# Q and K projected for both batches at once in seven block products, and kept in DRAM

### Which function is being tuned?

```python
def reference(...):
    # attention block
    q = hidden_states @ Wq + bq            # x: 2 x 512 x 512, Wq: 512 x 4096
    k = hidden_states @ Wk + bk
    v = hidden_states @ Wv + bv
    q = rms_norm(q, gq)                    # over all 4096 columns
    k = rms_norm(k, gk)
    q, k, v = (t.reshape(B, S, 32, 128).transpose(0, 2, 1, 3) for t in (q, k, v))
    attn = softmax(einsum('bhqd,bhkd->bhqk', q, k) / sqrt(128))
    out = einsum('bhqk,bhkd->bhqd', attn, v).transpose(0, 2, 1, 3).reshape(B, S, 4096)
    x = layernorm(x + out @ Wo + bo)
    # feed-forward block, each weight with a low-rank addition
    gate, up = matmul_lora(x, gate_w, ...), matmul_lora(x, up_w, ...)
    x = layernorm(x + matmul_lora(silu(gate) * up, down_w, ...))
    return x
```

### Which lines change?

K and Q are projected for both batches together, before any attention. For a pair of heads, the weight slab is seen as 2 x 2 blocks (head x half of the contraction), x transposed as 2 x 2 blocks (half of the contraction x batch). Seven products of blocks or of sums of blocks take the place of eight: four sums of weight blocks per slab (`combine`), and four sums of x blocks, made once at the start (`x_sum`). The results are put together from the products by VectorE and ScalarE, partly by accumulating in one PSUM bank that is read between products. There are 32 periods, one for each pair of heads and kind, with 42 matmuls each. ScalarE, and no longer VectorE, makes the high parts of the weights. Each result is stored to a DRAM scratch `kq_dram`; attention loads K and Q of each head from it, two buffers each (`kbuf`, `qbuf`). Four squares per period are still added on GpSimd. Q is scaled by `gqk` when it is split for attention. Batch 1's attention follows batch 0's merge directly, and batch 0's layer norm is interleaved with its start; the norm's rows have a region of their own (`res_a`). The diff, cut to its core:

```diff
+            xc_hi = sa("xc_hi", [P, 10, S], F32R)
+            xc_lo = sa("xc_lo", [P, 10, S], F32R)
+            acc = sa("acc", [P, 4, S])
+            kbuf = sa("kbuf", [P, 2, S])
+            qbuf = sa("qbuf", [P, 2, S])
+            xst = sa("xst", [P, KC, S])
+            os = sa("os", [P, HEADS, S])
...
+            def load_slab(n, w_v, p, r):
+                if not isinstance(n, int) or n > 1:
+                    sp.wait_ge(ws_a, 2 * (n - 1))
+                sp.dma_start(ws_stage[r][:, :, :], w_v[:, :, bass.ds(p * W2, W2)]).then_inc(slab_in[r], 16)
+            def store_c(j, n, r, kind, p):
+                sp.wait_ge((c11_ready, c21_ready, c12_ready, c22_ready)[j], n + 1)
+                sp.dma_start(kq_dram[kind, j // 2, bass.ds(2 * p + j % 2, 1), :, :].rearrange("a p n -> p (a n)"),
+                             c_out[r][:, (0, 1, 2, 3)[j], :]).then_inc(c_stored[j][r], 16)
+            def load_k(b, hh, e):
+                sp.dma_start(kbuf[:, e, :], kq_dram[0, b, bass.ds(hh, 1), :, :].rearrange("a p n -> p (a n)"))\
+                    .then_inc(k_in[e], 16)
...
+            def add_square(j, n, kind):
+                pool.wait_ge(squared[j], n + 1)
+                last = (JC21, JC11, JC22, JC12)[j]
+                m = {JC11: n, JC21: n + 1, JC22: n, JC12: n + 1}[j]
+                if not isinstance(m, int) or m > 0:
+                    pool.wait_ge(added[last], m)
+                total = acc[:, 2 * kind + j // 2, :]
+                nc.gpsimd.tensor_tensor(total, total, slots[:, 4 + j, :], ALU.add).then_inc(added[j], 1)
...
+            def period(kind, p, before2, before):
+                n = PAIRS * kind + p
+                if before2 is not None:
+                    add_square(JC12, n - 2, before2)
+                if before is not None:
+                    add_square(JC21, n - 1, before)
+                add_square(JC11, n, kind)
+                if before is not None:
+                    add_square(JC22, n - 1, before)
...
+            def p1_evict(n, i, r, kind, p):
+                act.wait_ge(p1_done, n + 1)
+                stored(JC11, i, r)
+                at = 4 * p + kind
+                nc.scalar.activation(c_out[r][:, JC11, :], bank[A_BANK[r]][:, :], ACT.Identity,
+                                     bias=b_kq[:, bass.ds(at, 1)]).then_inc(p1_out, 1)
...
+            def square(j, n, r):
+                act.wait_ge((c11_ready, c21_ready, c12_ready, c22_ready)[j], n + 1)
+                if not isinstance(n, int) or n > 0:
+                    act.wait_ge(added[j], n)
+                nc.scalar.activation(slots[:, 4 + j, :], c_out[r][:, j, :], ACT.Square).then_inc(squared[j], 1)
+            def qk_high(hh, e, i, pair):
+                act.wait_ge((k_in, q_in)[i][e], 16 * (pair + 1))
+                if i:
+                    nc.scalar.activation(qk_hi[e][:, 0, :], qbuf[:, e, :], ACT.Identity, scale=gqk[:, bass.ds(hh, 1)])\
+                        .then_inc(qk_hi_ready, 1)
+                else:
+                    nc.scalar.activation(qk_hi[e][:, 1, :], kbuf[:, e, :], ACT.Copy).then_inc(qk_hi_ready, 1)
...
+            def x_sum(s, in0, in1):
+                nc.vector.tensor_tensor(traw[:, s, :, :], in0, in1, ALU.subtract).then_inc(t_ready, 1)
+            def xb_low(j, src, dst, hi, n):
+                dve.wait_ge(xb_hi, n)
+                nc.vector.tensor_tensor(dst, src, f(hi), ALU.subtract).then_inc(xb_ready[j], 1)
+            def combine(n, i, r):
+                a11, a12 = ws_stage[r][:, 0:2, 0:P], ws_stage[r][:, 2:4, 0:P]
+                a21, a22 = ws_stage[r][:, 0:2, P:W2], ws_stage[r][:, 2:4, P:W2]
+                s2, s4, s1, s3 = (comb[r][:, s, :, :] for s in range(4))
+                if not isinstance(n, int) or n > 1:
+                    dve.wait_ge(ws_s13, n - 1)
+                dve.wait_ge(slab_in[r], 16 * (i + 1))
+                nc.vector.tensor_tensor(s1, a21, a22, ALU.add).then_inc(combined, 1)
+                nc.vector.tensor_tensor(s3, a11, a21, ALU.subtract).then_inc(combined, 1)
+                dve.wait_ge(combined, 4 * n + 1)
+                nc.vector.tensor_tensor(s2, s1, a11, ALU.subtract).then_inc(combined, 1)
+                dve.wait_ge(combined, 4 * n + 3)
+                nc.vector.tensor_tensor(s4, a12, s2, ALU.subtract).then_inc(combined, 1)
+            def low_a(n, r):
+                dve.wait_ge(ws_hi_a, 2 * n + 1)
+                nc.vector.tensor_tensor(ws_lo[r][:, 0:4, :], ws_stage[r][:, :, 0:P], f(ws_hi[r][:, 0:4, :]),
+                                        ALU.subtract).then_inc(ws_a, 1)
...
+            def low_s13(n, r):
+                dve.wait_ge(ws_hi_s13, n + 1)
+                nc.vector.tensor_tensor(ws_lo[r][:, 10:14, :], comb[r][:, 2:4, :, :].rearrange("p s k n -> p (s k) n"),
+                                        f(ws_hi[r][:, 10:14, :]), ALU.subtract).then_inc(ws_s13, 1)
+            def u2_add(n, r):
+                dve.wait_ge(p6_done, n + 1)
+                dve.wait_ge(p3_out, n + 1)
+                nc.vector.tensor_tensor(u_buf[r][:, :], bank[A_BANK[r]][:, :], u_buf[r][:, :], ALU.add).then_inc(u2_part, 1)
+            def c21_add(n, r):
+                dve.wait_ge(p7_done, n + 1)
+                dve.wait_ge(p4_out, n + 1)
+                out_ = c_out[r][:, JC21, :]
+                nc.vector.tensor_tensor(out_, bank[A_BANK[r]][:, :], out_, ALU.add).then_inc(c21_ready, 1)
+            def u3_sub(n, r):
+                dve.wait_ge(u2_part, n + 1)
+                nc.vector.tensor_tensor(u_buf[r][:, :], u_buf[r][:, :], bank[A_BANK[r]][:, :], ALU.subtract)\
+                    .then_inc(u3_part, 1)
+            def c11_add(n, r):
+                dve.wait_ge(p2_done, n + 1)
+                dve.wait_ge(p1_out, n + 1)
+                out_ = c_out[r][:, JC11, :]
+                nc.vector.tensor_tensor(out_, bank[B_BANK][:, :], out_, ALU.add).then_inc(c11_ready, 1)
+            def c12_add(n, i, r):
+                dve.wait_ge(p5_done, n + 1)
+                dve.wait_ge(u3_part, n + 1)
+                if not isinstance(n, int) or n > 1:
+                    dve.wait_ge(c_stored[JC12][r], 16 * i)
+                    dve.wait_ge(squared[JC12], n - 1)
+                nc.vector.tensor_tensor(c_out[r][:, JC12, :], bank[A_BANK[r]][:, :], u_buf[r][:, :], ALU.add)\
+                    .then_inc(c12_ready, 1)
+            def period(kind, p, r, before, following, first=(), second=(), third=()):
+                n = PAIRS * kind + p
+                if before is not None:
+                    u2_add(n - 1, 1 - r)
+                if following is not None:
+                    combine(n + 1, *following)
+                low_s13(n, r)
+                if following is not None:
+                    low_a(n + 1, following[1])
+                for work in first:
+                    work()
+                if before is not None:
+                    c21_add(n - 1, 1 - r)
+                    u3_sub(n - 1, 1 - r)
+                if following is not None:
+                    low_a22(n + 1, following[1])
+                    low_s24(n + 1, following[1])
+                for work in second:
+                    work()
+                c11_add(n, r)
+                if before is not None:
+                    c12_add(n - 1, before, 1 - r)
+                for work in third:
+                    work()
...
+            combine(0, 0, 0)
+            low_a(0, 0)
+            xb_low(0, xraw[:, 0, :, :], xT_lo[:, 2:4, :], xT_hi[:, 2:4, :], 1)
+            dve.wait_ge(xb_in[1], 16)
+            dve.wait_ge(xb_in[2], 16)
+            x_sum(0, xraw[:, 2, :, :], xraw[:, 1, :, :])
+            dve.wait_ge(xb_in[3], 16)
+            dve.wait_ge(t_ready, 1)
+            x_sum(1, xraw[:, 3, :, :], traw[:, 0, :, :])
+            dve.wait_ge(xb_in[0], 16)
+            dve.wait_ge(t_ready, 2)
+            x_sum(2, xraw[:, 0, :, :], traw[:, 1, :, :])
+            low_a22(0, 0)
+            low_s24(0, 0)
+            x_sum(3, xraw[:, 3, :, :], xraw[:, 2, :, :])
+            for j, s in ((1, 2), (2, 1), (3, 3), (4, 0)):
+                xb_low(2 + j, traw[:, s, :, :], xc_lo[:, 2 * j:2 * j + 2, :], xc_hi[:, 2 * j:2 * j + 2, :], 3 + j)
...
+                    dve.wait_ge(oT_used, (HEADS - 1) * b - 1)
+                    split_slab(0, use0(b, "attend"))
+                    add, stats, invert, apply = norm_parts(res_a, 0, 0, M_BANK, merged, res_ready)
+                    for c in range(TC):
+                        add(c)
+                    q_low(h0, 0, 0)
+                    for c in range(TC):
+                        stats(c)
+                    for c in range(TC):
+                        scale_scores(h0, 0, c, FIRST_S[b])
+                    for c in range(TC):
+                        invert(c)
+                    for half in range(2):
+                        normalise(h0, 0, half)
+                    for c in range(TC):
+                        apply(c)
+                    v_low(PAIRS * b, 0)
```

(197 more changed lines are left out.)

530 lines of the change are left out of this document (335 added, 195 removed).

### Where does the old version spend its time?

One profiled execution on the slowest core, in us unless ns is written; L12 is line 12 of the kernel. 1 busy time (PEld: TensorE's weight loads), 2 busy tenths in 40 slices (PEclk: granted clock), 3 DMA queues, 4 the chain that ended last, 5 costly groups with the idle time before them and its releaser, 6 DMA issues.

```text
span 1397.6 us, 24602 instructions
## 1 busy us (share of the span) xinstructions
PE 1381.7 (99%) x7339; PEld 1177.6 (84%) x7339; DVE 976.2 (70%) x2194; ACT 785.1 (56%) x1479; POOL 566.1 (41%) x639
## 2 busy tenths in 40 slices
PE   9999999999999999999999999999999989999998
PEld 7888888888888888888888888888888878888886
DVE  5555588888888877675555788888888777554324
ACT  4444467777777762234444777777777622233322
POOL 4555553233323337645555433233233456222212
PEclk9999999999999999999999999999999999999999
DMA  4333310011011023243333100110101242411002
GB/s 138 92 104 90 103 33 16 29 30 30 15 30 30 21 92 136 90 122 104 90 104 91 31 30 15 30 30 15 30 30 45 78 151 97 147 41 60 12 1 91
DMA packets 74479, 88.15 MB, mean 63 GB/s; under 512 B 4976, under 2 KB 59968, under 8 KB 74448
## 3 DMA queue, kind: packets, MB, share of 16 engines
q1 hardware_dynamic: 73808, 85.66, 20.0%
q0 software_dynamic: 640, 2.10, 0.4%
HBM read 83.55 MB, written 4.19 MB: 63 GB/s over the span
## 4 chain that ended last, share of the span: by engine, by line
PE 95%; DVE 2%; issue 1%; DMA 1%; POOL 0%; SPq 0%; ACT 0%; DVEq 0%; POOLq 0%; ACTq 0%
PE bank L1075 24%; PE bank L1077 24%; PE bank L1076 24%; PE bank L1187 8%; PE bank L1167 4%; PE bank L1163 4%; PE bank L1162 4%; DMA w_stage<-wo 1%; PE bank L1113 0%; PE bank L1097 0%; DVE pT_lo L912 0%; PE bank L1087 0%; DVE w_hi L753 0%; DVE w_lo L758 0%; POOL xT_lo L463 0%
## 5 line engine op out<-in xcount | busy, mean ns | idle before, releaser
L569 ACT ACTIVATE slots<-slots,neg_max,rq 128x512 f32<-128x512 f32 x256 | 208.5, 815 | 102.1 <-POOL neg_max L431 99.6
L416 POOL TENSOR_TENSOR slots<-slots 128x512 f32<-128x512 f32 x128 | 184.7, 1443 | 154.9 <-ACT slots L548 154.3
L912 DVE TENSOR_TENSOR pT_lo<-bank,pT_hi 128x512 fp32r<-128x512 f32 x256 | 176.3, 689 | 92.0 <-ACT pT_hi L575 92.0
L753 DVE CAST w_hi<-w_stage 128x512 fp32r<-128x512 f32 x224 | 101.2, 482 | 163.5 <-PE bank L1077 149.0
L1075 PE MATMUL bank<-xT_hi,w_hi 128*128 128x512 f32 x508 | 198.6, 391 | 0.5 <-DVE w_lo L758 0.5
L1077 PE MATMUL bank<-xT_hi,w_lo 128*128 128x512 f32 x508 | 197.7, 389 | 0.0
L1076 PE MATMUL bank<-xT_lo,w_hi 128*128 128x512 f32 x508 | 197.6, 389 | 0.0
L758 DVE TENSOR_TENSOR w_lo<-w_stage,w_hi 128x512 fp32r<-128x512 f32 x160 | 177.3, 1149 | 0.0
L894 DVE CUSTOM_DVE_ANT_0 slots<-bank,rk_rows 128x512 f32<-128x512 f32 x256 | 175.4, 686 | 0.6 <-issue 0.5
L575 ACT ACTIVATE pT_hi<-bank 128x512 fp32r<-128x512 f32 x256 | 144.8, 592 | 52.3 <-PE bank L1187 50.9
L424 POOL TENSOR_TENSOR qk_lo<-ks,qk_hi 128x512 fp32r<-128x512 f32 x64 | 84.2, 1316 | 166.9 <-ACT qk_hi L563 166.9
(11 more groups left out here) (162 smaller groups left out, 3088.7 us busy)
## 6 DMA issues: line engine op xcount, KB each, us to landing
w_stage<-wk SPq DMA_DIRECT2D x32, 512.0 KB, 3.8
w_stage<-wq SPq DMA_DIRECT2D x32, 512.0 KB, 3.8
w_stage<-wv SPq DMA_DIRECT2D x32, 512.0 KB, 3.8
w_stage<-wo SPq DMA_DIRECT2D x32, 512.0 KB, 3.3
gu_stage<-gate_w SPq DMA_DIRECT2D x5, 512.0 KB, 4.5
gu_stage<-up_w SPq DMA_DIRECT2D x5, 512.0 KB, 5.4
wd<-down_w SPq DMA_DIRECT2D x1, 2560.0 KB, 12.6
slots<-xT SPq DMA_DIRECT2D x2, 1024.0 KB, 6.2
```

What stands on the lines that cost most here:

```text
L416: nc.gpsimd.tensor_tensor(acc, acc, slots[:, 6 + u % 2, :], ALU.add).then_inc(sq_added, 1)
L569: nc.scalar.activation(slots[:, s, :], slots[:, s, :], ACT.Exp, bias=neg_max[:, s:s + 1], scale=rq[:, c:c + 1], accum_out=row_sum[:, s:s + ...
L912: nc.vector.tensor_tensor(pT_lo[:, j % 2, :], bank[2 + j % 2][:, :], f(pT_hi[:, j % 2, :]), ALU.subtract).then_inc(pT_ready, 1)
```

### What were the times without the change?

| | before |
|---|---|
| median of 3 runs | 1398.79 us |
| profiled execution: time / span | 1399.41 us / 1397.6 us |
| PE busy | 1381.7 us, 99% |
| VectorE (DVE) busy | 976.2 us, 70% |
| ScalarE (ACT) busy | 785.1 us, 56% |
| GpSimd (POOL) busy | 566.1 us, 41% |
| HBM read / written | 83.55 MB / 4.19 MB |
| chain that ended last | PE 95%, DVE 2%, issue 1%, DMA 1% |

### What happened to the run time?

New time over old: 1.0148, so slower.

The changed kernel took 1419.16 us (median of 4 runs, 1418.95 to 1419.94) against 1398.68 us for the kernel before: a ratio of 1.0148, 95% interval 1.0136 to 1.0160. It is 20 us slower.

A forecast was written before the change was run, and what follows sets the result against it. The prediction took TensorE to bound the kernel (95% of the chain that ended last). It summed 1398.8 - 43 + 13 + 10 + 3 = 1382, stated as 1381 us, range 1362 to 1402.

The forecast's parts named there:

- Gain on TensorE: Projection of both batches: 192 of 1,536 matmuls go, at 0.226 us each, 43.3 us less, all on TensorE's path.
- What VectorE gives back: Projection periods: VectorE needs 9.6 us against TensorE's 9.47, plus 0.3 for unlucky order; 32 x 0.4 = 13 us lost.
- VectorE's own work: Per projection period: four block sums 1.5 us, low parts 2.4 us, five combinations of 0.69 us; 7.4 us.
- The hold-up: Projection: each GpSimd addition costs VectorE about 0.54 us; four a period add 2.2 us to 7.4.
- The case named as the strongest on the other side: Projection: every GpSimd addition blocks VectorE 1.09 us; 11.8 us a period, 74 us lost, about 1442 us; slower given 0.14.
- The longer start: Second period waits for x's block sums, their low parts and the second slab; TensorE stands still about 10 us.
- Where one stage meets the next: Batch 1's attention, right behind the merge: layer norm additions and statistics ahead of its first softmax cost 3 us.

### Why the prediction failed

The main cause of the slowdown is that VectorE, and no longer TensorE, sets the time of the projection, because every addition of squares on GpSimd holds up one VectorE operation whose two operands lie in SBUF, for about 1 us. A period of 42 matmuls lasted 10.60 us where TensorE needs about 9.5. With these additions cut to one column, the kernel took 1392.8 us in place of 1419.2, and the period 9.63 us.

- **Gain on TensorE, forecast 43.3 us: right.** With the additions cut, TensorE is busy for all of 240 us in the projection, at the 0.227 us per matmul of before (a steady period of 42 takes 9.52 us; before, 48 took 10.88). Batch 0's attention took 323.0 us against 322.1, so the way of K and Q through DRAM costs next to nothing there.
- **What VectorE gives back, forecast 13 us, about 35 measured** (31 periods x 1.13 us above 9.47), of which the additions account for about 30: with them cut the mean period was 9.63 us, 0.97 less. This is the step that failed. VectorE's own work was estimated well: 7.4 us a period, and 176 of 240 us is 7.0 with the additions cut. The hold-up was put at 0.54 us per addition, taken from the projection of before. There VectorE was busy 57% of the time (33.93 of 60 us). Of the 58 additions that began between 20 and 180 us, 29 held up a subtraction, which then lost 1.1 us as now, and 28 overlapped no VectorE operation at all. (The hold-up works both ways: the 29 began while another subtraction ran and took 1.57 us on average, the 28 took 1.29.) In the changed kernel VectorE is busy without a gap, and each of 91 additions held up an operation with two SBUF operands: compared with the run without additions, the five operations that are held lose 2.86 us (the four sums) and 1.10 us (one low part) a period, 3.96 us for four additions, 0.99 us each. The case named as the strongest on the other side, 1.09 us for every addition, was the right one; its 11.8 us a period and 1442 us were too high mostly because the 7.4 us contain ends of operations that overlap the next one (10.60 - 3.96 leaves 6.6 us of unhindered steps), and by 0.1 us per addition.
- **Why the same additions were nearly free before.** Cut to one column in the kernel before, they gave 2.6 us (1396.05 us against 1398.67), although the held subtractions went from up to 1.78 us to 0.69 each. Nearly all of the loss appears only once the engine that is held up has no slack.
- **The longer start, forecast 10 us, 14.5 measured.** Right in kind, since TensorE waits for the block sums of x and what hangs on them, 5.1 and 3.7 us in its two long waits. The prediction left out the clock: behind the first of these waits 18 matmuls ran at 0.43 us each, at a granted clock of 0.53, which is about 3.6 us more. No run tests this part alone.
- **Where one stage meets the next, forecast 3 us, about 16 measured**: 7.3 us in batch 0's merge and 8.6 us in batch 1's attention. The first was not foreseen. ScalarE stood 9.7 us for the sum of batch 1's squares of Q, with high parts queued behind it; TensorE ran out of work for 5.9 us. With the root moved later the kernel took 1414.7 us, and the merge's stretch 97.2 us in place of 103.7. The second was under-sized: the layer norm and the load of the second `wv` slab stood ahead of what TensorE needed, and its clock fell to the lower level for 5 us. Reordered, the kernel took 1416.0 us and that stretch 325.8 us in place of 330.9.
- **The sum.** 43.3 gained; 35.0 + 14.5 + 7.3 + 8.6 given back, less 2.4 that returned between the last period and the first transpose (not followed): 20 us slower. With the additions cut, the root moved and batch 1's attention reordered, the kernel took 1379.7 us. That this is near the forecast of 1381 us is luck: that kernel leaves out nearly all of the additions, which the forecast meant to include. Alone the three edits add up to 34.0 us, together they gave 39.5. In the profiled execution of all three together the stretches up to the first transpose, of the merge and of batch 1's attention are 28.9, 6.6 and 4.1 us shorter, 39.6 in all; alone the edits shorten them by 28.9, 6.5 and 5.1, more than their medians show. Why each lone median lies 2 us short of its stretch was not followed in full.

The Trainium skill, "SBUF — State Buffer", section "Who interferes with whom", states the rule: a VectorE instruction with two SBUF inputs contends with a GpSimd instruction that reads SBUF, the later one waits until the other ends, and one with at most one SBUF input outside certain modes does not. The traces agree: an operation that began 0.11 us behind an addition of 1.34 us lasted 1.10 us longer, one that began 0.38 us behind an addition of 1.30 us lasted 0.77 us longer, and those that read PSUM keep 0.68 us. The page adds that DMA never contends with a compute engine; here sums took 0.42 us at 166 GB/s once the additions were gone.

### What carries over to other kernels?

Before work is moved from an engine that is full to one with room, add up the second engine's time at its new rate with every shared interface at its worst, since a rate of contention measured on a half-idle engine counts the hits that fell into idle time as free. For VectorE beside GpSimd, count each GpSimd operation on SBUF that overlaps two-operand SBUF work at most of its duration (here 0.99 us of 1.35). Where a change moves whole stages, walk through each in-order queue where the stages meet, and look for a wait (here a root of a sum) with urgent work behind it.

### What did the runs show of the hardware?

What a VectorE operation loses when GpSimd holds it up goes by what is left of GpSimd's operation and not by its own size: 1.10 us for 512 columns (0.68 to 1.78 us) and for 256 (0.41 to 1.51), and 1.0 us for 32 (0.19 to 1.18 in the median). Making the victim smaller saves none of it: with the four block sums cut to an eighth, the hold-up stayed at 3.9 us a period and fell in part on another operation, whose median went from 0.68 to 1.76 us. A wait of TensorE costs more than its own length when its clock falls behind it: in the merge TensorE stood for 5.9 us, and the granted clock was 0.76 and then 0.56 in two windows of 5 us; at the start it waited 5.1 us, and 18 matmuls then ran at 0.43 us each in place of 0.23.
